# A group norm's scale on another engine and in five slots of a pipeline: layer 0 of a two-layer convolution and scan kernel

## The edit

In slot 25 only `bn_aggr` stays with VectorE. The first matmul with `quad` comes in slot 26, four steps of ScalarE in slot 27, the second matmul in slot 28, and nine steps of ScalarE in slot 29. Every step works on one column of 128 partitions. TensorE waits for the last of them ahead of slot 31.

```diff
@@ -383,9 +383,6 @@
 
 
 
-        norm1_vector, norm1_tensor, norm1_scalar = group_norm_scale(
-            nc.vector, nc.tensor, nc.scalar, nc, (s_gv, s_gp, s_ga), stats1[:], CPB * XT, gtmp, p_op, quad[:],
-            1e-5, gsc[:, 1:2], gbi[:, 1:2])
         NPIECE = CPB * XT
         S_NORM1 = NPIECE // 2 + 1
 
@@ -625,8 +622,14 @@
                         last.then_inc(s_op, 1)
 
                 for S in range(SLOTS):
-                    if S == S_NORM1:
-                        norm1_tensor(0, 0, 0)
+                    if S == S_NORM1 + 1:
+                        pe.wait_ge(s_gv, 1)
+                        nc.tensor.matmul(p_op[:, 0:1], quad[:], gtmp[:, 0:1], start=True, stop=True).then_inc(s_gp, 1)
+                    if S == S_NORM1 + 3:
+                        pe.wait_ge(s_ga, 4)
+                        nc.tensor.matmul(p_op[:, 1:2], quad[:], gtmp[:, 2:3], start=True, stop=True).then_inc(s_gp, 1)
+                    if S == S_OP:
+                        pe.wait_ge(s_ga, 13)
                     pairs = pairs_at(S)
                     new = tile(S, 0)
                     to_fold = chunk_at(S, S_XP[2] + 1)
@@ -767,9 +770,43 @@
                         wait(act, s_hin, hins(i))
                         nc.scalar.activation(HA[:, j], rows(p_in[:, N - 2 * W:N]), ACT.Copy).then_inc(s_hout, 1)
 
+                def norm1_shift():
+                    own_m, own_v, dev, mean = gtmp[:, 0:1], gtmp[:, 1:2], gtmp[:, 2:3], gtmp[:, 3:4]
+                    act.wait_ge(s_gp, 1)
+                    nc.scalar.activation(mean, p_op[:, 0:1], ACT.Copy).then_inc(s_ga, 1)
+                    nc.scalar.activation(dev, p_op[:, 0:1], ACT.Identity, bias=own_m, scale=-1.0).then_inc(s_ga, 1)
+                    act.wait_ge(s_ga, 2)
+                    nc.scalar.activation(gtmp[:, 7:8], dev, ACT.Square).then_inc(s_ga, 1)
+                    act.wait_ge(s_ga, 3)
+                    nc.scalar.activation(dev, gtmp[:, 7:8], ACT.Identity, bias=own_v).then_inc(s_ga, 1)
+
+                def norm1_scale():
+                    mean, var, lg, half, t = (gtmp[:, n:n + 1] for n in range(3, 8))
+                    scale, bias = gsc[:, 1:2], gbi[:, 1:2]
+                    act.wait_ge(s_gp, 2)
+                    nc.scalar.activation(var, p_op[:, 1:2], ACT.Copy, bias=1e-5).then_inc(s_ga, 1)
+                    act.wait_ge(s_ga, 5)
+                    nc.scalar.activation(lg, var, ACT.Ln).then_inc(s_ga, 1)
+                    act.wait_ge(s_ga, 6)
+                    nc.scalar.activation(half, lg, ACT.Exp, scale=-0.5).then_inc(s_ga, 1)
+                    act.wait_ge(s_ga, 7)
+                    nc.scalar.activation(t, half, ACT.Square).then_inc(s_ga, 1)
+                    act.wait_ge(s_ga, 8)
+                    nc.scalar.activation(lg, t, ACT.Copy, scale=var).then_inc(s_ga, 1)
+                    act.wait_ge(s_ga, 9)
+                    nc.scalar.activation(t, lg, ACT.Copy, bias=1.5, scale=-0.5).then_inc(s_ga, 1)
+                    act.wait_ge(s_ga, 10)
+                    nc.scalar.activation(scale, t, ACT.Copy, scale=half).then_inc(s_ga, 1)
+                    act.wait_ge(s_ga, 11)
+                    nc.scalar.activation(t, mean, ACT.Copy, scale=scale).then_inc(s_ga, 1)
+                    act.wait_ge(s_ga, 12)
+                    nc.scalar.activation(bias, t, ACT.Copy, scale=-1.0).then_inc(s_ga, 1)
+
                 for S in range(SLOTS):
-                    if S == S_NORM1:
-                        norm1_scalar(0, 0, 0)
+                    if S == S_NORM1 + 2:
+                        norm1_shift()
+                    if S == S_NORM1 + 4:
+                        norm1_scale()
                     c = chunk_at(S, S_LN + 2)
                     if c is not None:
                         act.wait_ge(s_rsb, c + 1)
@@ -983,7 +1020,7 @@
                             nc.vector.bn_stats(stats1[:, n, :], stage(n)).then_inc(s_st, 1)
                     if S == S_NORM1:
                         vec.wait_ge(s_st, NPIECE)
-                        norm1_vector(0, 0, 0)
+                        nc.vector.bn_aggr(gtmp[:, 0:2], stats1[:].rearrange("p n s -> p (n s)")).then_inc(s_gv, 1)
                     a, b, r = tile(S, L_SCAN), tile(S, L_CONV), out_at(S, S_OV)
                     if a is not None:
                         scan(a, 0)
```

## The computation

```python
def _gn(v, G=32, eps=1e-5):
    g = v.reshape(B_, G, C_ // G, H_, W_)
    m = jnp.mean(g, axis=(2, 3, 4), keepdims=True)
    s = jnp.var(g, axis=(2, 3, 4), keepdims=True)
    return ((g - m) / jnp.sqrt(s + eps)).reshape(v.shape)

def _L0_conv_ref(hidden_states, ...):
    x = hs @ in_proj_w.T                       # 768 -> 1536
    xs = depthwise 3x3 conv of x, + conv_b; xs = xs * sigmoid(xs)
    dt, Bs, Cs = jnp.split(xs_seq @ x_proj_w.T, ...)
    delta = softplus(dt @ dt_w + dt_b)
    dA = exp(delta * A); dBu = delta * u * Bs  # 4 states
    _, states = associative_scan(comb, (dA, dBu), axis=2)
    y = sum over states of states * Cs, + D_param * u
    y = layer norm of y over the 1536 channels
    return y @ out_proj_w.T

x = x + _L0_conv_ref(_gn(x), ...)
x = x + _L1_conv_ref(_gn(x), ...)
```

## Baseline

| | us |
|---|---|
| median of 3 runs | 3673.28 (3671.46 to 3675.80) |
| the profiled execution: its time | 3673.72 |
| its span in the trace | 3671.9 |
| mean granted TensorE clock | 0.964 |

### One profiled run, no edit

How to read it: one execution, slowest core, us unless ns; L and a number is a source line. 1 busy time by engine, 2 the same in 40 slices (tenths; PEclk the granted TensorE clock), 3 DMA queues, 4 the chain that set the end, 5 groups by cost and what they waited for, 6 DMA issues and landing times. The chain is left out here.

```text
span 3671.9 us, 39405 instructions
## 1 busy us (share of the span) xinstructions
PE 3390.5 (92%) x10888; PEld 1749.1 (48%) x10888; DVE 2870.0 (78%) x4117; ACT 2381.2 (65%) x4127; POOL 2345.8 (64%) x1557
## 2 busy tenths in 40 slices
PE   5875699999999999999999999998898999999999
PEld 4432234333343344434334343343346877767787
DVE  4469999999999978999999999999744345565532
ACT  1357787888888867888888888887525555543211
POOL 0139898999999977999999999999830001112111
PEclk7897899999999999999999999998998999999999
DMA  7244355655555544555655556555533223356664
GB/s 289 81 145 114 95 135 153 164 138 148 144 154 159 141 122 124 153 143 148 167 138 153 142 149 166 137 149 148 142 97 100 64 85 108 117 192 207 211 199 152
DMA packets 217179, 529.93 MB, mean 144 GB/s; under 512 B 24744, under 2 KB 45928, under 8 KB 214016
## 3 DMA queue, kind: packets, MB, share of 16 engines
q1 hardware_dynamic: 173952, 376.39, 32.5%
q0 software_dynamic: 43008, 151.02, 18.7%
HBM read 346.17 MB, written 80.48 MB: 116 GB/s over the span
## 5 line engine op out<-in xcount | busy, mean ns | idle before, releaser
L577 PE MATMUL p_in<-xn,win_v 128*128 128x512 f32 (+1 forms) x2304 | 1068.6, 613 | 117.9 <-ACT halo L768 80.5
L593 PE MATMUL p_op<-uy,wout_ring 128*128 128x512 f32 x2160 | 986.7, 606 | 32.5 <-DVE x_res L975 32.5
L940 DVE TENSOR_TENSOR_SCAN p_da<-p_da,state,g_ring 128x512 f32<-128x512 f32 x672 | 827.4, 1277 | 91.6 <-ACT p_da L727 55.7
L912 POOL TENSOR_TENSOR g_ring<-du,B_bc 128x2048 f32<-128x2048 f32 x192 | 870.6, 4534 | 16.2 <-DMA B_bc<-bc_scratch 1.3
L961 DVE SCALAR_TENSOR_TENSOR p_cv<-win_v,conv_w,p_cv 128x512 f32<-128x512 f32 x960 | 722.8, 753 | 89.4 <-ACT p_cv L789 68.5
L577 PEld LDWEIGHTS p_in<-xn,win_v 128*128 128x128 f32 x2304 | 443.4, 198 | 697.5 <-issue 697.5
L593 PEld LDWEIGHTS p_op<-uy,wout_ring 128*128 128x128 f32 x2160 | 401.1, 192 | 608.1 <-issue 543.0
L727 ACT ACTIVATE p_da<-delta,A 128x512 f32<-128x512 f32 x768 | 499.4, 682 | 12.9 <-ACT state L732 0.6
L946 DVE TENSOR_TENSOR g_ring<-p_da,C_bc 128x512 f32<-128x512 f32 x768 | 486.8, 675 | 0.0
L1392 PE MATMUL banks<-x_split,w_split 128*128 128x512 f32 x1152 | 459.8, 399 | 10.2 <-DVE x_split L1595 5.3
L1394 PE MATMUL banks<-x_split,w_split 128*128 128x512 f32 x1152 | 451.2, 392 | 0.0
(11 more groups left out here) (220 smaller groups left out, 4116.3 us busy)
## 6 DMA issues: line engine op xcount, KB each, us to landing
g_ring<-g_ring POOLq DMA_DIRECT2D x192, 512.0 KB, 5.3
win_v<-in_win SPq DMA_DIRECT2D x192, 384.0 KB, 3.1
wout_ring<-wout_scratch SPq DMA_DIRECT2D x184, 384.0 KB, 3.8
x_ring<-x_scratch SPq DMA_DIRECT2D x192, 256.0 KB, 2.7
q_scratch<-q_ring POOLq DMA_DIRECT2D x96, 256.0 KB, 2.5
x_split<-q_scratch SPq DMA_DIRECT2D x96, 256.0 KB, 3.5
out<-x_ring POOLq DMA_DIRECT2D x96, 256.0 KB, 2.9
x_res<-in_x SPq DMA_DIRECT2D x90, 256.0 KB, 4.3
```

What stands on the lines that cost most here:

```text
L577: last = nc.tensor.matmul(p_in[:, 0:n], WR[:, i % NW, t, :], XN[:, t, off:off + n], start=(t == 0), stop=(t == XT - 1))
L593: last = nc.tensor.matmul(p_op[:], OR[:, e % NO, k - h * HALF, :], ucol(c * K + k), start=(k == 0), stop=(k == K - 1))
L912: nc.gpsimd.tensor_tensor(G[:, i % NG], DU[:].unsqueeze(1).broadcast_to([P, NS, N]), BB[:], ALU.mult).then_inc(s_dbu, 1)
L940: nc.vector.tensor_tensor_scan(bank, bank, G[:, i % NG, n, :], init, ALU.mult, ALU.add)\
```

## Measured

Change in run time: -0.34%.

| | before | after |
|---|---|---|
| median, 6 runs each | 3672.37 us (3670.70 to 3676.00) | 3659.35 us (3656.83 to 3663.33) |
| ratio to before | | 0.9966, 95% interval 0.9955 to 0.9977 |
| the profiled execution: its time | 3673.72 us | 3656.83 us |
| its span | 3671.9 us | 3655.0 us |

The change makes the kernel 13.0 us faster, 0.34%; the interval allows 8.4 to 16.5 us. Of the distance to the forecast 0.9 us is the kernel before: the forecast started from its first three runs, 3673.28 us, and all six have 3672.37 us.

A forecast was written before the change was run, and what follows sets the result against it. VectorE was taken to bound the changed slots, and TensorE the rest of layer 0 from 452 us. The terms -10.0 + 0.9 + 1.1 + 0.3 = -7.7 us gave 3665.6 us, range 3661 to 3671 us.

The forecast's parts named there:

- VectorE sets the pace there: Where the change acts, VectorE was taken as the pace setter: busy 24.67 of 25 us after the norm, TensorE 14.94.
- a gain goes on one for one: What slots 25 to 30 gain was to move the start of TensorE's saturated stretch, and the end, by as much.
- The 10.0 us for the chain: Between bn_aggr's end and VectorE's next scan: ten one-column steps, 10.0 us, all gained when they leave VectorE.
- The charge for the thirteen steps of ScalarE, 0.9 + 1.1 us: Slot 27's four added steps counted in full, 0.9 us; of slot 29's nine, 2.1 us long, some 1.1 us.
- VectorE's waits for ScalarE's decays: Between 375 and 470 us VectorE waits 7.5 us for decays, taken to show that ScalarE is not free.
- The 0.3 us of slack at the handover to TensorE: Where the gain passes to TensorE, 0.3 us was charged as lost.
- The rival, that ScalarE with its table loads is the true bound of slots 26 to 29: In slots 26 to 29 the stall returns and 3.0 us of steps add, giving 3676 us; slower had chance 0.06.

## Afterwards

### Why the prediction missed its range

**The main cause.** The kernel is faster because VectorE's chain of ten one-column steps left slot 25 of the pipeline, where VectorE sets the pace and ScalarE and TensorE follow it. From bn_aggr to the first scan of the next slot the kernel before took 22.82 us, the changed one 12.65 us: 10.2 us. At the first scan of slot 32 it is 10.5 us, and from there on TensorE is saturated and carries the lead on: from 440 to 465 us it is busy all 25.00 us in the changed kernel and 18.10 us in the one before. With the chain in its old slot, but with each two-tensor step reading one tensor and a column as scalar operand, 6.5 us of the 10.5 came back; so the larger part was VectorE standing behind GpSimd operations, up to 3.28 us for one column.

**That VectorE sets the pace there and that a gain goes on one for one** held for slot 25. Two extra bn_aggr of VectorE (2.8 us) in slot 25 cost 3.8 us up to slot 32, and 2.6 of it in that slot. It did not hold for all of the slots 25 to 30: the same two in slot 27 cost 0.4 us.

**The 10.0 us for the chain** held: 10.2 us.

**The charge for the thirteen steps of ScalarE, 0.9 + 1.1 us, was the step that failed.** The steps took 0.77 and 2.26 us on ScalarE, as forecast in length, but none of it reached slot 32: with the steps and the matmuls left out the stretch up to there took 89.41 us, with them 89.10. The prediction read VectorE's waits for ScalarE's decays as a sign that ScalarE was full. ScalarE itself waits in the same slots, and an earlier delay shortens such a wait: behind the four steps its wait for TensorE went from 2.43 to 1.95 us, and behind the nine its waits of 0.82 and 0.33 us for VectorE and of 0.36 us for GpSimd were gone, and one of 1.20 us for TensorE was 0.77 us.

**The 0.3 us of slack at the handover to TensorE** was not there either: 10.2 us in slot 25 became 10.5 us at slot 32, and 10.2 us in the kernel without the steps.

**The sum.** With these terms right the forecast is -10.5 us, 3662.8 us from the 3673.28 of before, inside its range. So the charge of 2.0 us and the slack of 0.3 us do not by themselves explain a time below the range; 0.9 us more is the median of the kernel before, 3672.37 us in all six runs. The measured median is 13.0 us down, with 8.4 to 16.5 us as its interval, so the 10.5 us shown fit it, and the further 2.5 us are not attributed. Stretches with the same instructions differ between the traces by as much. Slots 0 to 24 took 262.4 to 265.7 us in eight traces, and slots 32 to 207 took 2226.3 us in the changed kernel's, 2229.9 in the kernel before's, and in the six experiments three times 2229.8 to 2229.9, twice 2226.7 and once 2228.9. The changed kernel's trace has the low end of both. The differences are TensorE's and go with its granted clock: in slots 190 to 207 the same matmuls were busy 167.6 us at a mean clock of 0.89 in the kernel before and 162.6 us at 0.91 in the changed one, in slots 0 to 24 198.9 us at 0.84 and 195.0 us at 0.85. Why the clock was granted otherwise is not shown, and whether it is chance that the changed kernel had more of it stays open: the four kernels whose traces took 2228.9 us or less there (the changed one, the one without the steps, the one with one tensor operand, the one with the steps of ScalarE all in slot 25) have medians 2.2 to 3.3 us further down than their stretch to slot 32 accounts for, the three at 2229.8 us and more 0.3 to 1.3 us less far, and each median is uncertain by about 4 us. The range was too narrow on that side, as its lower end left only 4.6 us for the error of the sum, the spread of the medians and this.

**The rival, that ScalarE with its table loads is the true bound of slots 26 to 29 and the stall would come back there,** fell: the stall did not come back, as slots 26 to 29 took the same time before and after within 0.3 us each, 11.47 and 11.46, 15.02 and 15.06, 11.34 and 11.35, 11.59 and 11.90.

**What the prediction did not see** is that the move to ScalarE was not needed for the gain. With all of VectorE's steps left on it, but spread over slots 25, 27, 29 and 31, the stretch took 89.44 us: VectorE waits 3.4 us for ScalarE in slot 27 and again in slot 31 anyway, and the steps went into those waits. The move alone, all in slot 25, brought 6.7 us: ScalarE then came 2.4 us late with its part of the convolution. Two extra bn_aggr that cost 3.8 us in slot 25 cost 0.4 us in slot 27, as VectorE's wait there went from 3.47 to 1.10 us.

### What to carry to other kernels

Price a small serial piece by the slot in which it stands: find which engine leads there, and look for a slot in which that engine waits for another one later on, since 2.8 us of VectorE cost 3.8 us in one slot and 0.4 us two slots on. Before charging work to a helper engine, read that engine's own waits in the slot, not only who waits for it. Tiny VectorE operations with two SBUF tensors beside a busy GpSimd are to be written with one tensor and a column as the scalar operand: that alone, with nothing moved, brought 6.5 us of the stretch.

### What the runs showed of the hardware

- A VectorE product, sum or difference of two [128, 1] columns in SBUF lasted until the GpSimd operation beside it ended, 3.28 us at worst, and 0.16 us when none ran. The five such steps of the kernel before that were stretched ended within 0.03 us of one. In the kernel with the steps spread on VectorE, one that began at 389.39 us, 0.18 us before the record of a GpSimd operation, also ended with it (391.16 and 391.14 us). The same product as tensor_scalar with the second column as its operand took 0.21 us next to the same GpSimd operations.
- One-column activations of an SBUF column took 0.20 us with immediate scale and bias, and 0.29 us with a column as scale or bias. The Trainium skill, page "ScalarE: Activation LUTs", section "What ACT_TABLE_LOAD costs", puts the addition of such an operand at about 93 ns; the 0.09 us here agree.
- The same instructions in slots 190 to 207 took 197.1 us in three executions, 199.6 in one and 201.6 to 201.7 in four. The mean granted clock was 0.90 to 0.91 in the three and 0.89 in the four, and the same 431 matmul records were busy 162.6 to 163.8 us and 167.4 to 167.6 us; VectorE was busy 160.7 to 160.9 us in all. From slot 32 to slot 92 the eight take the same time within 0.5 us, and in slot 97, just behind the start of the second batch, four take 17.8 us and four 20.2 to 20.5 us; what picks one of the ways was not tried.
